# First batch's preparation re-ordered, encoder tail and graph encoder in one phase, mask halves of the last step on VectorE

## The edit

Four things are done. First, the set-up phase is gone and its two identities are made on GpSimd at the head of the attention. The first batch's k is projected into its own PSUM bank without waiting for q's evictions; q and k of that batch are split on VectorE, half by half, ahead of the value evictions; the constant rows of the stacks are written at the very start; the weight loads of V and O go out on ScalarE's queue; the stack loads of the first batch are cut in two halves of four heads, the first half on two queues; TensorE does the natural scores behind the first half and puts the mask transposes and the second batch's projections between them.

Second, in the last step of the attention VectorE masks all four heads from unit 3 on, and GpSimd adds the inputs of the second batch for the layer norm that is done ahead.

Third, the tail and the graph encoder become generators in one phase: the tail's last layer norm is interleaved with the graph encoder's weight preparation and first scores, whose loads are issued from the tail's third-last step. The graph encoder uses the tail's PSUM tiles. Fourth, the transposed h (`hS`) has two buffers, filled for batches 0 and 1 ahead of the encoder.

```diff
@@ program: setup() removed, encoder_tail() and gat_encoder() joined
-        setup(nc, consts)
...
-        encoder_tail(nc, B, x, attn_dram, F, h_dram, consts, ahead)
-        gat_encoder(nc, B, h_dram, neg_dram,
+        encoders(nc, B, x, attn_dram, F, h_dram, neg_dram,
...
@@ attention, SyncE and both DMA queues
+        def load_rows(queue, p, heads, t, loaded):
+            stack = (q_stack, k_stack)[t][p]
+            for s, parts in enumerate(PARTS):
+                queue.dma_start(stack[s * DH:(s + 1) * DH, heads, :],
+                                part_dram[:, parts[t], t, :].rearrange("(h d) n -> d h n", d=DH)[:, heads, :]).then_inc(loaded, 16)
...
-            sp.dma_start(wv[:], Wv[0:NV].rearrange("r p n -> p r n")).then_inc(wv_in, 16)
...
+                if isinstance(n, int) and n == 0:
+                    load_rows(nc.sync, p, slice(0, HPG), 0, first_half_loaded)
+                    for t in range(2):
+                        load_rows(nc.sync, p, slice(HPG, HEADS), t, stack_loaded)
...
@@ attention, GpSimd
+            if not general:
+                make_identities(nc, pool, consts, zeroed, made)
...
-                split_qk(0)
-                split_rest(0)
             split_qk(1)
             split_rest(1)
...
-                    mask_pair(b, p, u, first)
+                    if not (last and u >= CH - 1):
+                        mask_pair(b, p, u, first)
...
+            nc.gpsimd.tensor_tensor(late[:, 2], late[:, 2], ahead["bo_rows"][:].rearrange("p (a d) -> p a d", a=1).broadcast_to([P, CH, D]),
+                                    ALU.add).then_inc(pool_x_bo_ready, 1)
+            norm0.take_root(pool, 0)
+            pool.wait_ge(pool_x_bo_ready, 1)
+            nc.gpsimd.tensor_tensor(late[:, 3], late[:, 2], late[:, 3], ALU.add).then_inc(pool_res_ready, 1)
+            norm0.take_root(pool, 1)
...
@@ attention, ScalarE
+            nc.scalar.dma_start(wv[:], Wv[0:NV].rearrange("r p n -> p r n")).then_inc(wv_in, 16)
...
+            take_qk(0, 0, misc[:])
+            take_qk(0, 1, st_ps[:, 0, :])
+            if general:
+                take_rest(0)
+            else:
+                for t in range(2):
+                    act.wait_ge(first_rest, t + 1)
+                    nc.scalar.activation(qk_part[:, 1, t], qk_rest[:, t], ACT.Copy).then_inc(first_part1, 1)
+            act.wait_ge(parts_out, 16)
+            load_rows(nc.scalar, 0, slice(0, HPG), 1, first_half_loaded)
+            if not general:
+                measure_adj(0, True)
             for k in range(NMASK):
                 take_mask(0, 0, k, True)
             take_x(1)
-            take_qk(1, 0)
-            take_qk(1, 1)
-            take_rest(1)
+            take_qk(1, 0, misc[:])
+            take_qk(1, 1, misc[:])
+            take_max(0, 0, 0)
             if not general:
                 make_neg(0, 0, 0)
                 make_neg(0, 0, 1)
-                measure_adj(0, True)
-            take_max(0, 0, 0)
+            take_rest(1)
             exp_pair(0, 0, 0, True)
...
@@ attention, VectorE
+            for p in range(2):
+                nc.vector.memset(k_stack[p][KROWS:STACK, :, :], 1.0).then_inc(stack_ones, 1)
...
+            def mask_both(b, p, u):
+                dve.wait_ge(gathered, b * UNITS + u - 1)
+                dve.wait_ge(mask_ready, (b + 1) * NMASK)
+                for pair in range(2):
+                    dve.wait_ge(exp_done, (b * UNITS + u) * 2 + pair + 1)
+                    last = nc.vector.tensor_tensor(
+                        masked[:, u % 2, 2 * pair:2 * pair + 2, :], probs[:, u % 2, 2 * pair:2 * pair + 2, :],
+                        maskT[p][:, 0, u % CH, :].rearrange("p (a n) -> p a n", a=1).broadcast_to([P, 2, N]), ALU.mult)
+                last.then_inc(mask_done, 1)
...
+            if not general:
+                for t in range(2):
+                    dve.wait_ge(qk_ready, 2 * (t + 1))
+                    nc.vector.tensor_tensor(qk_rest[:, t], qk[:, t], qk_part[:, 0, t], ALU.subtract).then_inc(first_rest, 1)
+                for t in range(2):
+                    dve.wait_ge(first_part1, t + 1)
+                    last = nc.vector.tensor_tensor(qk_part[:, 2, t], qk_rest[:, t], qk_part[:, 1, t], ALU.subtract)
+                last.then_inc(parts_ready, 1)
...
@@ attention, TensorE
+            nc.tensor.matmul(st_ps[:, 0, :], wk[:], xT[:], start=True, stop=True).then_inc(qk_done, 1)
             pe.wait_ge(qk_ready, 2)
-            project_qk(0, 1)
-            pe.wait_ge(qk_ready, 4)
...
+            pe.wait_ge(first_half_loaded, 2 * len(PARTS) * 16)
             for k in range(NPG):
                 natural(0, 0, 0, k)
+                if k == 0:
+                    pe.wait_ge(v_ready, V0 + CH)
+                    turn_mask(0, 0)
+                if k == 1:
+                    for m in range(1, NMASK):
+                        pe.wait_ge(mask_ready, m)
+                        turn_mask(0, m)
+                if k == 3:
+                    pe.wait_ge(mask_ready, NMASK)
+                    turn_x(1)
+                if k == 5:
+                    project_qk(1, 0)
+                if k == 7:
+                    pe.wait_ge(qk_ready, 6)
+                    project_qk(1, 1)
+            pe.wait_ge(stack_ones, 2)
             turn_max(0, 0)
+            pe.wait_ge(stack_loaded, 2 * len(PARTS) * 16)
...
@@ the tail's SyncE stream
         def step(b, p, m, f1=True, f2=True, b1=True, b2=True, b3=True):
             if b3:
                 after(res_ready, b + 2)
                 load(b + 3, 1 - p)
+            elif b2:
+                gat_first_loads(sp)
...
@@ the graph encoder: tiles and first loads
-        hS, hR = sb("hS", [P, N]), sb("hR", [P, N])
+    hS, hR = sb2("hS", [P, N]), sb("hR", [P, N])
...
+        for p in range(2):
+            sp.wait_ge(h_stored[p], 32)
+            sp.dma_start(hS[p][:], h_dram[p]).then_inc(hS_in[p], 16)
...
+def encoders(nc, B, x, attn_dram, F, h_dram, neg_dram, gat_weights, out, consts, ahead):
...
+        def in_turn(tail, gat):
+            next(tail)
+            next(gat)
+            next(tail)
+            next(gat)
...
```

More of the change, by code:

```diff
@@ L230, in load_stacks @@
                     after(st_done, (n - 1) * UNITS * 2)
[L231 to L234, removed]
+                if isinstance(n, int) and n == 0:
[4 more added lines that the diff above has]
+                    for t in range(2):
+                        load_rows(nc.sync, p, slice(0, HEADS), t, stack_loaded)
             def store_neg(n):
@@ L643, in step @@
                             read_b(b, p, u - 1, first, last)
-                        mask_unit(b, p, u, 0, 0, first)
+                        if last and u >= CH - 1:
+                            mask_both(b, p, u)
+                        else:
+                            mask_unit(b, p, u, 0, 0, first)
                         if early:
@@ L842, in step @@
                         for r in range(R):
-                            gather(pb, pp, pu, r)
+                            gather(pb, pp, pu, r, last and u > 0)
                     if u == 3 and not last:
@@ L948, in _, with make_identities @@
             last.then_inc(z_turned, 1)
[L951 to L965, removed]
+def make_identities(nc, pool, consts, zeroed, made):
+    for k, name in enumerate(("ident_f", "ident_b")):
+        m = consts[name]
+        nc.gpsimd.memset(m[:], 0.0).then_inc(zeroed, 1)
+        pool.wait_ge(zeroed, k + 1)
+        nc.gpsimd.affine_select(out=m[:], in_=m[:], compare_op=ALU.not_equal, fill=1.0, base=0,
+                                pattern=[[-1, P]], channel_multiplier=1).then_inc(made, 1)
 def feed_forward_loads(sp, w1_sb, w2_sb, w1, w2, loaded):
@@ new lines, in tensor, with turn, turn_z1, turn_z2 @@
+    def tensor(pe):
+        def turn(src, dst, done):
+            for c in range(CH):
+                last = nc.tensor.transpose(dst[:, c * P:(c + 1) * P], src[:, c, :], ident_f[:])
+            last.then_inc(done, 1)
+        def turn_z1(n):
+            pe.wait_ge(z1_ready, n + 1)
+            if not (isinstance(n, int) and n == 0):
+                pe.wait_ge(yT_b2_ready, n)
+            turn(z1_first if isinstance(n, int) and n == 1 else z1, z1_ps, z1_turned)
+        def turn_z2(n):
+            pe.wait_ge(z2_ready, n + 1)
+            if not (isinstance(n, int) and n == 0):
+                pe.wait_ge(h_ready, n)
+            turn(z2, z2_ps, z2_turned)
+        def ff_second(n, p):
+            pe.wait_ge(gelu_ready, (n + 1) * FC)
+            pe.wait_ge(yT_b2_ready, n + 1)
+            if not (isinstance(n, int) and n < 2):
+                pe.wait_ge(z2_ready, n - 1)
+            for c in range(CH):
+                for f in range(FC):
+                    nc.tensor.matmul(y_ps[p][:, c, :], gT[p][:, f, c * P:(c + 1) * P], w2_sb[:, f, :],
+                                     start=(f == 0), stop=False)
```

(44 more changed lines are left out.)

1164 lines of the change are left out of this document (580 added, 584 removed).

## What the kernel has to compute

```python
# encoder 1: attention with 8 heads; adj is 0/1 for these inputs
q = (src @ Wq + bq); k = (src @ Wk + bk)                 # per head, dh = 16
attn = softmax(einsum('bhid,bhjd->bhij', q, k) / sqrt(dh))
for r in range(4):
    v_r = src @ Wv[r] + bv[r]
    out = out + einsum('bhij,bhjd->bhid', attn * (adj == r), v_r)
attn_out = out @ Wo + bo
x = _ln(src + attn_out, g1, beta1)
h = _ln(x + gelu(x @ W1 + b1) @ W2 + b2, g2, beta2)
# encoder 2: two graph-attention layers and a feed-forward, on h
def _gat(h, adj, W, a):
    Wh = h @ W
    e = leaky_relu(Wh @ a[:128] + swapaxes(Wh @ a[128:], 1, 2), 0.2)
    return softmax(where(adj > 0, e, NEG), axis=1) @ Wh
g = _gat(_gat(h, adj, W1, a1), adj, W2, a2)
y = _layernorm(h + g, g_ln1, b_ln1)
out = _layernorm(y + relu(y @ w_ff1 + b_ff1) @ w_ff2 + b_ff2, g_ln2, b_ln2)
```

## Baseline

| what | value |
|---|---|
| time, median of 3 | 1315.0 us |
| profiled execution, its own time | 1316.58 us |
| profiled execution, span | 1314.7 us |
| TensorE busy | 1176.8 us (90%) |
| VectorE busy | 952.5 us (72%) |
| ScalarE busy | 757.3 us (58%) |
| GpSimd busy | 627.0 us (48%) |
| TensorE busy in 0 to 20, 20 to 40, 40 to 60 us | 8.90, 8.55, 13.48 us |
| TensorE busy in 740 to 780, 780 to 820 us | 30.40, 32.37 us |
| TensorE busy in 920 to 940, 940 to 960, 960 to 980 us | 10.56, 9.90, 13.48 us |
| mean granted TensorE clock in those last three | 0.84, 0.65, 0.78 |
| TensorE busy in 840 to 900 us | 60.00 us |

### Its profile

How to read it: one execution, slowest core, us unless ns; L and a number is a source line. 1 busy time by engine, 2 the same in 40 slices (tenths; PEclk the granted TensorE clock), 3 DMA queues, 4 the chain that set the end, 5 groups by cost and what they waited for, 6 DMA issues and landing times. The chain is left out here.

```text
span 1314.7 us, 23522 instructions
## 1 busy us (share of the span) xinstructions
PE 1176.8 (90%) x7244; PEld 599.6 (46%) x7244; DVE 952.5 (72%) x2174; ACT 757.3 (58%) x1129; POOL 627.0 (48%) x460
## 2 busy tenths in 40 slices
PE   5599999999999999999999959999569999999995
PEld 2133333323333333333333326777436767777674
DVE  2588888887888888888889755554268787877852
ACT  2366666667666666756675535555146666656651
POOL 4165656656565666656665435554001323233242
PEclk9999999999999999999999989999779999999998
DMA  4916526553753565365436021221322322233110
GB/s 108 149 46 109 99 91 111 90 103 79 136 88 88 96 104 98 94 112 88 100 76 115 22 73 63 96 96 48 105 79 82 99 87 96 72 96 103 56 49 25
DMA packets 88188, 115.83 MB, mean 88 GB/s; under 512 B 9665, under 2 KB 61249, under 8 KB 88129
## 3 DMA queue, kind: packets, MB, share of 16 engines
q1 hardware_dynamic: 88128, 115.12, 39.0%
HBM read 81.54 MB, written 33.55 MB: 88 GB/s over the span
## 5 line engine op out<-in xcount | busy, mean ns | idle before, releaser
L332 POOL TENSOR_TENSOR masked_f<-probs_f,maskT_f 128x1024 f32<-128x1024 f32 x128 | 272.8, 2131 | 277.5 <-DVE masked_f L562 111.4
L531 DVE TENSOR_REDUCE row_max_f<-nat_ps_f 128x1 f32<-128x512 f32 x512 | 327.2, 683 | 81.7 <-PE nat_ps_f L750 79.2
L432 ACT ACTIVATE probs_f<-st_ps_f 128x1024 f32<-128x1024 f32 x256 | 251.2, 1023 | 85.6 <-PE st_ps_f L763 84.3
L750 PE MATMUL nat_ps_f<-k_stack_f,q_stack_f 96*128 96x512 bf16 x512 | 169.9, 396 | 39.8 <-DVE row_max_f L531 18.5
L562 DVE TENSOR_TENSOR masked_f<-probs_f,maskT_f 128x1024 f32<-128x1024 f32 x128 | 171.9, 1343 | 5.7 <-issue 3.4
L780 PE MATMUL out_ps_f<-masked_f,v_stat_f 128*32 128x512 f32 x1024 | 141.9, 604 | 3.3 <-POOL masked_f L332 3.3
L750 PEld LDWEIGHTS nat_ps_f<-k_stack_f,q_stack_f 96*128 96x128 bf16 x512 | 40.1, 98 | 216.1 <-DVE row_max_f L531 144.0
L780 PE MATMUL out_ps_f<-probs_f,v_stat_f 128*32 128x512 f32 x1024 | 138.1, 612 | 0.4
L763 PE MATMUL st_ps_f<-q_stack_f,k_stack_f 99*128 99x512 bf16 x512 | 134.4, 381 | 0.4
L1647 DVE SCALAR_TENSOR_TENSOR g_tm<-g_a_ps,g_col,g_a 128x512 f32<-128x512 f32 x128 | 86.8, 741 | 25.3 <-ACT g_col L1473 17.0
L1486 ACT ACTIVATE g_E<-g_tm,g_neg_top 128x512 f32<-128x512 f32 x128 | 90.6, 710 | 25.1 <-issue 12.1
(11 more groups left out here) (154 smaller groups left out, 1903.5 us busy)
## 6 DMA issues: line engine op xcount, KB each, us to landing
adj_in_f<-in_adj SPq DMA_DIRECT2D x16, 1024.0 KB, 5.2
g_neg<-neg SPq DMA_DIRECT2D x32, 512.0 KB, 3.3
part<-qk_part_f SPq DMA_DIRECT2D x16, 768.0 KB, 3.2
q_stack_f<-part SPq DMA_DIRECT2D x96, 128.0 KB, 6.3
k_stack_f<-part SPq DMA_DIRECT2D x96, 128.0 KB, 6.9
neg<-neg_out_f SPq DMA_DIRECT2D x16, 512.0 KB, 10.5
x_in_f<-in_x SPq DMA_DIRECT2D x16, 256.0 KB, 2.8
attn<-attn_sb_f SPq DMA_DIRECT2D x16, 256.0 KB, 2.0
```

Of the source, the lines that this page charges most:

```text
L332: nc.gpsimd.tensor_tensor(masked[:, u % 2, 2:4, :], probs[:, u % 2, 2:4, :], maskT[p][:, 0, u % CH, :].rearrange("p (a n) -> p a n", a=1). ...
L432: nc.scalar.activation(probs[:, u % 2, 2 * pair:2 * pair + 2, :], st_ps[:, 2 * pair:2 * pair + 2, :], ACT.Exp, scale=SCALE).then_inc(exp_d ...
L531: nc.vector.tensor_reduce(row_max[:, g, k // 2, c:c + 1], nat_ps[:, j, :], AX_X, ALU.max).then_inc(nat_used, 1)
L750: nc.tensor.matmul(nat_ps[:, j, :], q_stack[p][0:KROWS, h, c * P:(c + 1) * P], k_stack[p][0:KROWS, h, :], start=True, stop=True).then_inc( ...
```

## Measured

New time over old: 0.976, so faster.

| | before | after |
|---|---|---|
| time, median | 1315.23 us (1314.76 to 1316.74) | 1283.38 us (1279.48 to 1286.3) |
| profiled execution, its own time | 1316.58 us | 1282.03 us |
| profiled execution, span | 1314.7 us | 1280.2 us |
| TensorE busy | 1176.8 us (90%) | 1166.5 us (91%) |
| VectorE busy | 952.5 us (72%) | 959.0 us (75%) |

The ratio is 0.976, with a 95% interval of 0.9744 to 0.9775: the changed kernel is 31.9 us faster at the median, and the interval allows 29.6 to 33.7 us. In the two profiled executions the spans differ by 34.5 us. Here is where they come from, by the start of the same instruction in both traces.

What follows compares the result with a forecast made beforehand. The prediction took TensorE, busy 90% of the span, to set the time, with holes in three places; gains there of 11 + 4.5 + 16.5 = 32 us gave 1283 us, between 1273 and 1297.

Steps and rivals of the forecast that it cites:

- the three chains: Start, seam behind the attention, seam ahead of the graph encoder: TensorE's holes; what the change takes there comes off the end.
- The start, predicted 11 us: Kernel start: natural scores 15 us earlier, less 2 to 3 us for interleaved work and 2 us for stacks: 11 us.
- interleaving giving back 2 to 3 us: Start: mask transposes and projections now standing between the natural scores cost 2 to 3 us of the gain.
- the prediction's own terms, 16.6, 7.6 and 2: Start: stack loads begin at 16.6 us, half of the 15.2 us of loads, 2 us for queues shared with the second half.
- the allowance of 2 us for the second batch's stacks holding TensorE: Start: the second batch's stacks, made later relative to the first scores, may hold TensorE for 2 us.
- The attention's end, predicted 4.5 us: Seam behind the attention: GpSimd's last 2.42 us mask falls away and the second batch's layer norm starts earlier: 4.5 us.
- The earlier start of the second batch's layer norm: Seam behind the attention: the layer norm that ends the phase at 780.8 us starts earlier; part of the 4.5 us.
- The seam ahead of the graph encoder, predicted 16.5 us: Between tail and graph encoder: weight preparation and scores run while VectorE normalises the last batch; 16.5 us with the clock's share.
- the 16 us computed: Seam ahead of the graph encoder: VectorE's first join starts at about 935 us instead of 951, 16 us earlier.
- The other 0.5 us, for a higher granted clock behind a shorter hole: Seam ahead of the graph encoder: a higher granted clock behind the shorter hole may give 0.5 us more.
- The sum: Whole kernel: start, attention's end and graph encoder seam, 11 + 4.5 + 16.5 = 32 us, giving 1283 us.
- The slower way: Start and joined phase: contending stacks stall TensorE at every natural score, loads and stores delayed; 35 us lost, 1318 us; slower 0.015.

## Afterwards

### Why the prediction came out right, and where its terms were off

The main cause of the measured outcome, 31.9 us less at the median, is that three stretches in which TensorE waited for a single chain got shorter, and the dense stages behind them, where TensorE is busy nearly all the time, carried each gain to the end. Two of the three are large. The start alone took the kernel before from 1316.0 to 1299.8 us, and the joining of tail and graph encoder (with two buffers for h) alone took it to 1301.8 us. The third is small: the last step's mask alone took it from 1315.9 to 1311.0 us.

**That the gains reach the end.** The prediction said that what leaves the three chains comes off the end. That held: the lead of 34.7 us at the graph encoder's first join (VectorE's first operation on its scores) was 34.7 us in the last dense stage and 34.5 us at the end of the profiled execution.

**The start, predicted 11 us.** The direction and the first two steps were close: parts of q and k ready at an estimated 13 us (14.2 measured), first natural scores at 26.5 (26.46 measured), interleaving giving back 2 to 3 us (1.8 measured). That the first scores came out to 0.1 us is partly luck: the loads began 1.1 us later than estimated (17.67 against 16.6) and took 0.8 us less than the 9.6 put on them, and the prediction's own terms, 16.6, 7.6 and 2, add up to 26.2. The step that failed is the allowance of 2 us for the second batch's stacks holding TensorE. There is no such hold: a fixed stretch behind the first scores, from a gather (the matmuls that apply the probabilities to the values) to a group of natural scores, took 12.45 us before and 12.45 us after. The start gave 13.2 us in the traces of the two kernels. With only the start changed the time fell by 16.2 us, but the trace of that kernel has the same 13.1 us in the start, and most of the rest in matmul groups elsewhere that ran at another clock. Of the 15.5 us to the first natural scores 9.0 lie ahead of the loads, where the parts are ready earlier, and 6.4 in the halved loads: with only the start changed and the stacks loaded whole, on one queue, the kernel took 7.6 us more than with the halves; TensorE's first natural scores came 6.4 us later, 5.4 of it between the first load and the scores.

**The attention's end, predicted 4.5 us.** It gave 2.9 us between the two traces. In the kernel with only this part it gave 3.4 us in the trace; that kernel's time fell by 5.0 us, but its trace also lacks three groups at less than full clock that the one of before has, elsewhere. So the term was put 1.1 to 1.6 us too high. One half of its mechanism is right: VectorE's mask lets the last gather start 3.6 us earlier. What the gain rests on is this mask, not GpSimd's additions. With these put back on VectorE the changed kernel took 1283.06 us against 1283.38, the same within their intervals. The earlier start of the second batch's layer norm, which the prediction counted on, was eaten up by GpSimd's addition running beside VectorE's normalising operations, which took 2.06 us instead of 1.11.

**The seam ahead of the graph encoder, predicted 16.5 us.** Relative to the tail's last layer norm the first join moved by 16.6 us (950.95 to 916.26, less the 18.1 us that the tail itself came earlier), close to the 16 us computed. The other 0.5 us, for a higher granted clock behind a shorter hole, did not come. The prediction took the long hole in TensorE for what lowers the clock, but a short one stands right ahead of the first gather, 3.34 us before and 3.27 us after, and the gather took 5.40 us in both. In the joined phase the second buffer for h keeps this hole: it lets the second scores run early, at a granted clock of 0.57, and then nothing is left for TensorE until the gather's input is there. With one buffer the changed kernel took 1279.9 us, 3.5 us less, and the kernel before with the joined phase took 1296.7 us instead of 1301.8. The traces place 2.4 us of this at the seam, in both pairs; another 1.5 us is a late group of feed-forward matmuls at another clock (3.89 us instead of 5.40), which is not shown to be the buffer's. So part of the change worked against the rest, by 2.4 us in the traces, and the prediction has no term for the second buffer.

**The sum.** 11 + 4.5 + 16.5 = 32 us, 31.9 measured. Part of that agreement is luck: the start was put 2.2 us too low and the attention's end 1.6 too high by the traces, which give the three parts 13.2 + 2.9 + 16.6 = 32.7 us. Another 2.5 us of the 34.5 us between the two spans come from the attention's middle, which the change leaves alone. In it the profiled execution of before ran two short stretches at less than full clock (granted 0.91 over 20 us each, eight gather matmuls taking 1.94 us instead of 1.06) and that of after ran through. The changed kernel's executions spread over 6.8 us, those of before beside them over 2.0 us; the traces of the other kernels have none, one or two such groups in the attention, at other places, so the spread may be that, but this was not tested.

**The parts and the whole.** In their times the three parts alone add up to 16.2 + 14.2 + 5.0 = 35.4 us, 3.5 us more than all of them together. The traces show no loss in this: at their own stretches the three parts alone give 13.1 + 3.4 + 16.1 = 32.6 us, and together 32.7. The rest, as far as single profiled executions can tell for medians, is in groups of matmuls that ran at full clock in one execution and at less in another.

**What stays open.** What puts such a group at less than full clock is not shown. Nor was the halving of the loads separated from the second queue.

**The slower way.** The prediction's strongest rival had TensorE waiting at every natural score, because the stacks' loads contend, and the joined phase delaying its loads and stores, for 1318 us; it gave no source for the 35 us in that. Neither the changed kernel nor the one with only the start changed shows it: once the first half of the stacks is there, the first group's natural scores wait 1.3 us at most, for VectorE's maxima, and none waits for a load. In the changed kernel the joined phase held the tail back by 0.4 us at most (a lead of 18.5 us at its first matmul, 18.1 at its last layer norm).

### What to carry to other kernels

Where an engine is busy all through the dense stages, the heads and seams are read as single chains, term by term, and what they lose is counted in full at the end. A second buffer is worth its place only when the load it frees was the last thing waited for: here the next long group waited for GpSimd in any case, and the buffer only moved TensorE's filler work to the far side of a hole. When work is moved to an idle engine to relieve a chain, look at which operations of the relieved engine will then run beside it. And when a gain of a few us is compared between two traces, line them up group by group: here single groups at another clock made 3 us and more of the difference, and the time of a kernel with one part changed would have put them down to that part.

### What the runs showed of the hardware that was not expected

A wait can pay. TensorE's gather behind an idle stretch of 3.3 to 3.7 us took 5.40 us at a granted clock of 0.69 to 0.72 (with only the start changed, behind 3.15 us, it even took 6.48 us at 0.57); the same gather right behind 3.7 us of unbroken work took 3.81 to 3.94 us at 0.95 to 0.97, although in the changed kernel with one buffer that work itself ran at 0.50, the lower of the clock's two levels (1.2 GHz against 2.4). The Trainium skill, "TensorE: Matmul & The Clock Gate", section "What's actually happening", says that the slow clock is the default and that activity releases it; the traces agree with it, and show for this seam that it matters where the activity lies relative to the next long group.

VectorE's four normalising operations (128x128 f32 each) took 2.06 us beside a GpSimd addition of 1.27 us, and 1.11 us without it. The Trainium skill, "SBUF — State Buffer", section "Who interferes with whom", has the two engines share a port pair that one of them holds for a whole instruction, and names this kind of VectorE operation among those that can take it. The trace agrees: the addition starts 0.05 us ahead of the four, and all of the loss is in the first of them, which took 1.30 us where the others took 0.33.

The granted clock dips in dense stages too: twice for a few microseconds within 20-us stretches of before's attention, in which TensorE was busy for 18 of the 20 us. In the changed kernel's profiled execution the same stretches, equally busy, had none. A later group, eight feed-forward matmuls behind a wait of 1.54 us, took 5.40 us in the traces of the kernel before, of the changed kernel, of the one with GpSimd's additions back on VectorE and of the joined phase alone, and 3.89 us in the other five. These 1.5 us are larger than the 0.24 us that the additions moved.
